# Decays inside a 32-token block stored by head, then token; norm_w moved to the gated output; the low half of the output weights made on GpSimd

## The chip, the cores and the metric

The kernel runs as one program on the 8 NeuronCores of one Trainium2 chip. Each core works by itself: core `c` has batch row `c // 2` and owns half of its 512 tokens for the last stages; nothing is exchanged. The metric is the device time in microseconds of the slowest core. Below, PE is TensorE, DVE is VectorE, ACT is ScalarE, POOL is GpSimd and SP is SyncE, whose queue issues nearly all transfers.

## The reference, cut to what matters

A decoder layer of three parts, each behind a layer norm: a state-space mixer, a quantized product that stands where cross attention would, and a top-p mixture of 8 experts. The change is in the mixer:

```python
proj = hidden_states @ in_proj_w.T                 # gate | xBC | dt
xBC  = silu(conv4(xBC) + conv_b)                   # x (64 heads of 16), B, C (128 states)
dt   = softplus(dt + dt_bias);  A = -exp(A_log)
# per head h, with c = cumsum(dt * A):
# y[t] = sum over s <= t of  (C[t].B[s]) * exp(c[t] - c[s]) * dt[s] * x[s]   + D * x[t]
hg = y * silu(gate)                                # 1024 channels
y  = hg * rsqrt(mean(hg * hg) + eps) * norm_w
x  = x + y @ out_proj_w.T                          # [512, 1024] @ [1024, 512]
```

`norm_w` multiplies a channel of `hg` before the contraction over channels; it can equally multiply the row of the output weights that belongs to that channel. The kernel holds each matrix of a large product as a high and a low bf16 half, `v = high + low`, and forms high*high + high*low + low*high.

## The kernel before, in words

The mixer goes in eight groups `q` of 8 heads (128 channels). The loop `for i in TURN` (i from -1 to 8) is written once for each engine, with `n = i + 1`, `c = i + 2`, `y = i - 1`: in one turn the engines work on four groups at different ages. All order is by hand: each engine's program order, and counting semaphores.

The sum over `s <= t` is split by distance. Pairs in different 128-token tiles go through a state (`sa`, `state(n, k)`, lines 949 to 957, with `decay` on POOL, line 557, and matmuls at lines 1429 and 1438); pairs in different 64- and 32-token parts of a tile through matmuls at lines 1450 and 1453 (bank 3, counted by `lnd`); pairs inside a 32-token block through explicit decays. These last are what the change's first part is about:

- `difference(c)`, POOL, line 578: `eb = cB - c32` for 8 heads, 4 tiles, 32 target tokens; 1024 values on each of 128 partitions (the source token). `cB` and `c32` have the head innermost; `eb` is stored `(x t h)`, head innermost as well. It waits for `cin` (ACT's `conv_in` of this turn), and, before it overwrites the buffer of two groups ago, for `placed` of that buffer's two units: all their transfers have landed.
- ACT, lines 727 and 728: Relu and Exp over the 1024 values, with a table load.
- `mask(n)`, DVE, line 937: two multiplications of 512 values each with `gm32` (B.C of the block, masked), `gm32` broadcast over the innermost heads. Each counts up `prd`.
- SP, line 484: for each half ("unit" u = 2n, 2n+1), four transfers of 64 KB put the 32 x 32 blocks on the diagonal of `placed_m[u % 3]`, which is zero elsewhere. Ahead of these in the turn SP issues `decays_in` (line 427), and `wout_in` (line 413).
- PE, line 1466, in the next turn: 32 f32 matmuls (64 records), weights 128 x 32 (`xp`), moving operand `placed_m[..][:, x_, :, 2p+a]`: 128 columns, one of every 8 f32 values, so 32 bytes apart. Four of them go side by side, to four 32-row groups of bank 7.

PE's order in a turn: four transposes (line 1408), the projection `proj` (12 matmuls of 128 x 512, lines 1310 to 1312), lines 1429, 1438, 1450, 1453, 1466, the `gate` projection (12 more at lines 1310 to 1312). DVE's order: lines 970, 980, 988, 991, 995, 954, the convolution `conv` (line 890, three instructions), 1012, 1016, 1020, 1024 (the gated output `h`, counted by `yd`), 957, the two masks 937, 957, 1032, 1035. ACT's: 727, 728, `conv_in` 675, `conv_out` 684, then 738 (`hth = h`, bf16), 740 (square), 743 (`wout_h = wst * norm_w`, bf16), and `gate_silu` 721. POOL's: `to_end` twice (line 562, counted by `x64d`, `x32d`), `decay` 557, `difference` 578, `decay` 557, the sum of squares 604.

The second part of the change touches lines 738, 743, 1032 (`htl = h - hth`) and 1035 (`wout_l = wst * norm_w - wout_h`, counted by `wout_low`, for which `wout_in` on SP and the output projection `out_proj` on PE wait).

After the loop come the last output projections, the quantized part and the experts. In turn 6 SP issues the first two expert weights, `weights(0)` and `weights(1)` (line 438), right behind `decays_in`; ACT converts them (`weight_high`, line 647) ahead of line 738 of turn 7.

Of the kernel before, what the change touches and what calls it, by code (L numbers as in the profile page):

```python
# [7 lines left out]
ALU = mybir.AluOpType  # L8
# [4 lines left out]
P = 128  # L13
# [15 lines left out]
BL = 32  # L29
# [47 lines left out]
def decoder_layer(nc, x, guw, guwT, dnw, dnwT, winT, conv_w, conv_b, dt_bias, a_log, d_skip,  # L77
                  norm_w, woutT, rwT, sel, gateT, upT, downT, cums, spread, out):
    with ExitStack() as ctx:
# [61 lines left out]
        placed_m = [v.rearrange("p (x t h) -> p x t h", x=2, h=QH) for v in units]  # L141
# [261 lines left out]
        def _(sp):  # L403
# [50 lines left out]
            for i in TURN:  # L454
                n, y = i + 1, i - 1
                if 1 <= n < NX:
                    if n >= 3:
                        sp.wait_ge(yd, n - 2)
                    decays_in(n)
                if i == 0:  # L460
                    sp.wait_ge(subd, 2)
                    cums_in(2)
                if i == 1:
                    sp.wait_ge(subd, 4)
                    cums_in(3)
                if i == 3:
                    sp.wait_ge(subd, 6)
                    sp.dma_start(xc, x).then_inc(ld_res, 16)
                if 1 <= n < NX - 1:
                    wout_in(n + 1)  # L470
                if i == 6:
                    sp.wait_ge(subd, NX)
                    weights(0)
                    weights(1)
                for u in (2 * n, 2 * n + 1) if 0 <= n < NX else ():
                    if u < 3:
                        sp.wait_ge(s_zero, u + 2)
                    sp.wait_ge(prd, u + 1)
                    if u >= 3:
                        sp.wait_ge(ind, u - 2)  # L480
                    v = eb[n % 2].rearrange("p (y x n) -> p y x n", y=2, x=2)[:, u % 2]
                    for j in range(NB):
                        r = slice(j * BL, (j + 1) * BL)
                        sp.dma_start(placed_m[u % 3][r, :, r].rearrange("p x t h -> p x (t h)"), v[r]  # L484
                                     ).then_inc(placed[u % 3], 16)
# [24 lines left out]
        def _(pool):  # L510
# [58 lines left out]
            def difference(c):  # L569
# [4 lines left out]
                if c >= 2:  # L574
# [4 lines left out]
                    eb[c % 2].rearrange("p (x t h) -> p x t h", x=TT, h=QH),  # L579
# [7 lines left out]
            for i in TURN:  # L587
# [11 lines left out]
                if 0 <= n < NX:  # L599
                    decay(n, 2)  # L600
                if 0 <= y < NX - 1:
# [19 lines left out]
        def _(act):  # L621
# [101 lines left out]
            for i in TURN:  # L723
# [12 lines left out]
                if 0 <= y:  # L736
                    act.wait_ge(yd, y + 1)
                    nc.scalar.activation(hth[:, y, :], hg[y % 2], ACT.Copy).then_inc(hid, 1)
                    act.wait_ge(sqa, y + 1)
                    nc.scalar.activation(sqb, hg[y % 2], ACT.Square).then_inc(sqd, 1)  # L740
                if 0 <= n < NX:
                    act.wait_ge(ld_wout[n % 2], 16 * (n // 2 + 1))
                    nc.scalar.activation(wout_h[:, n, :], wst[:, n % 2], ACT.Identity,
                                         scale=nw[:, n:n + 1]).then_inc(wout_high, 1)
# [90 lines left out]
        def _(dve):  # L835
# [95 lines left out]
            def mask(n):  # L931
# [3 lines left out]
                for half in range(2):  # L935
                    v = eb[n % 2][:, half * 512:(half + 1) * 512].rearrange("p (x h) -> p x h", h=QH)
                    nc.vector.tensor_tensor(
                        v, v, gm32[:, 2 * half:2 * half + 2].rearrange("p x t -> p (x t)").unsqueeze(2
                                                                      ).to_broadcast([P, 2 * BL, QH]),
# [19 lines left out]
            for i in TURN:  # L959
# [70 lines left out]
                if y >= 0:  # L1030
                    dve.wait_ge(hid, y + 1)
                    nc.vector.tensor_tensor(htl[:, y, :], h, hth[:, y, :], ALU.subtract).then_inc(lod, 1)
                if 0 <= n < NX:
                    dve.wait_ge(wout_high, n + 1)
                    nc.vector.scalar_tensor_tensor(out=wout_l[:, n, :], in0=wst[:, n % 2], scalar=nw[:, n:n + 1],
                                                   in1=wout_h[:, n, :], op0=ALU.mult,
                                                   op1=ALU.subtract).then_inc(wout_low, 1)
# [270 lines left out]
        def _(pe):  # L1308
# [89 lines left out]
            for i in TURN:  # L1398
# [57 lines left out]
                if 0 <= i < NX:  # L1456
                    for half in range(2):
                        u = 2 * i + half
                        pe.wait_ge(placed[u % 3], 64 * (u // 3 + 1))
                        for x_ in range(2):  # L1460
                            tt = 2 * half + x_
                            for a in range(2):
                                for p in range(4):
# [3 lines left out]
                                                           placed_m[u % 3][:, x_, :, 2 * p + a],  # L1467
# [221 lines left out]
```

## Time and profile before

| | us |
|---|---|
| median of 3 runs | 487.62 |
| their range | 486.53 to 513.18 |
| span of the profiled execution, slowest core | 485.8 |
| spans of the 8 cores in it | 480.4 to 485.8 |
| mixer loop in it, about | 37 to 160 |
| experts in it, from about | 222 |

The span runs from the first to the last instruction of the slowest core (core 1); the median is 1.8 us above it. In the rows, a line such as "L1466 PE MATMUL out<-in ... x64" is a group of instructions of line 1466: start, time from the first start to the last end, engine, line, operation, tiles, shape, count. Brackets give the idle time of the engine just before it and what ended it. PE's records overlap, since matmuls are pipelined: rates are read from start to start. Granted clock 1.00 is 2.4 GHz, 0.50 is 1.2 GHz.

### The profile page before, as it was taken

Reading aid. Unit: us, or ns where it says so; the run is one execution under the profiler, and the core shown is the slowest. Engines: PE = TensorE matmul, PEld = TensorE weight load, DVE = VectorE, ACT = ScalarE, POOL = GpSimd, SP = SyncE. Lnnn points to the kernel's source line nnn. Section 1 sums busy time; section 2 is a strip of 40 time slices with the busy share of each in tenths; the row PEclk is TensorE's granted clock in tenths of the full one; section 3 lists DMA queues with packets and bytes.
Section 4 is the critical chain, followed back from the end, with each engine's and each line's share of the span. In section 5 each row is a group of like instructions: output and inputs, shape, how many; then the busy total and the mean of one; then the engine's idle time right before and its main releaser. Section 6 shows DMA issues by size and latency. Waiting matters only on the chain.

```text
span 485.8 us, 9509 instructions; the slowest of 8 cores (480.4 to 485.8 us)
## 1 busy us (share of the span) xinstructions
PE 436.9 (90%) x3320; PEld 304.6 (63%) x3320; DVE 337.5 (69%) x512; ACT 242.2 (50%) x325; POOL 90.6 (19%) x100
## 2 busy tenths in 40 slices
PE   0798799999999937757999999999999999999997
PEld 0556666666665525333985885867858678587683
DVE  2678958888888888886486685683875748748131
ACT  1579636655552533752465663563553636636020
POOL 5355634554531003012600000000000000000000
PEclk9899699999999967958999999999999999999999
DMA  5977577353466942010687478475594774843001
GB/s 129 279 211 162 112 164 161 97 180 96 97 144 197 304 160 86 3 44 1 210 268 240 151 228 263 154 230 169 160 291 124 247 221 134 279 130 110 2 1 43
DMA packets 59775, 76.23 MB, mean 157 GB/s; under 512 B 6544, under 2 KB 43920, under 8 KB 59344
## 3 DMA queue, kind: packets, MB, share of 16 engines
q1 hardware_dynamic: 58576, 75.51, 53.6%
q8 instruction: 27, 0.44, 0.4%
q10 hardware_dynamic: 1152, 0.12, 0.2%
q14 instruction: 20, 0.16, 0.1%
HBM read 70.50 MB, written 0.92 MB: 147 GB/s over the span
## 4 chain that ended last, share of the span: by engine, by line
PE 66%; DVE 12%; issue 8%; ACT 6%; POOL 2%; DMA 2%; SPq 1%; DVEq 1%; POOLq 0%; ACTq 0%
PE ps L1310 19%; PE ps L1311 19%; PE ps L1312 19%; PE ps L1466 3%; DMA spread_c<-in_upT 2%; PE ps L1450 1%; PE ps L1453 1%; SPq L484 1%; POOL xs L562 1%; DVE win L944 1%; PE ps L1557 1%; DVE wsc L1140 1%; ACT decays L727 1%; DVE cacc L890 1%; PE ps L1438 1%
## 5 line engine op out<-in xcount | busy, mean ns | idle before, releaser
L1310 PE MATMUL ps<-bT,win 128*128 128x256 bf16 x256 | 69.8, 273 | 1.0 <-DVE cT L1238 1.0
L1311 PE MATMUL ps<-cT,win 128*128 128x256 bf16 x256 | 69.8, 273 | 0.0
L1312 PE MATMUL ps<-bT,workb 128*128 128x256 bf16 x256 | 69.8, 273 | 0.0
L1312 PE MATMUL ps<-bT,win 128*128 128x256 bf16 x256 | 69.8, 273 | 0.0
L1310 PE MATMUL ps<-bT,worka 128*128 128x256 bf16 x256 | 69.8, 273 | 0.0
L1311 PE MATMUL ps<-cT,worka 128*128 128x256 bf16 x256 | 69.8, 273 | 0.0
L1290 DVE TENSOR_TENSOR gs<-cacc,ps 128x512 f32<-128x512 f32 x32 | 21.9, 683 | 55.4 <-ACT cacc L825 55.2
L825 ACT ACTIVATE cacc<-ps 128x512 f32<-128x512 f32 x32 | 18.8, 588 | 62.6 <-PE ps L1312 62.6
L817 ACT ACTIVATE xn<-gs 128x512 bf16<-128x512 f32 x32 | 20.1, 629 | 59.8 <-DVE gs L1290 57.5
L1293 DVE TENSOR_TENSOR spread_c<-gs,xn 128x512 bf16<-128x512 f32 x32 | 23.3, 728 | 27.0 <-ACT xn L817 27.0
L1273 DVE TENSOR_TENSOR workb<-room,worka 128x1024 bf16<-128x1024 f32 x32 | 37.4, 1221 | 2.8 <-ACT worka L647 2.8
L647 ACT ACTIVATE worka<-room 128x1024 bf16<-128x1024 f32 x32 | 31.4, 1040 | 0.0
L1466 PE MATMUL ps<-room,worka 128*32 128x128 f32 x512 | 31.3, 412 | 0.0
L1273 DVE TENSOR_TENSOR win<-room,win 128x1024 bf16<-128x1024 f32 x24 | 28.1, 1221 | 2.3 <-ACT win L647 2.3
L647 ACT ACTIVATE win<-room 128x1024 bf16<-128x1024 f32 x28 | 27.7, 1041 | 2.7 <-DMA room<-in_gateT 2.2
L1310 PE MATMUL ps<-xn,win 128*128 128x512 bf16 x72 | 28.1, 390 | 0.4 <-ACT gs L721 0.4
L1310 PEld LDWEIGHTS ps<-bT,win 128*128 128x128 bf16 x256 | 25.1, 98 | 4.7 <-issue 1.5
L1311 PE MATMUL ps<-xn,win 128*128 128x512 bf16 x72 | 28.0, 389 | 0.0
L1312 PE MATMUL ps<-xn,win 128*128 128x512 bf16 x72 | 27.8, 386 | 0.0
L1310 PEld LDWEIGHTS ps<-bT,worka 128*128 128x128 bf16 x256 | 25.1, 98 | 3.3
L1311 PEld LDWEIGHTS ps<-cT,worka 128*128 128x128 bf16 x256 | 25.1, 98 | 3.3
L1311 PEld LDWEIGHTS ps<-cT,win 128*128 128x128 bf16 x256 | 25.0, 98 | 3.2
(274 smaller groups left out, 979.1 us busy)
## 6 DMA issues: line engine op xcount, KB each, us to landing
room<-in_downT SPq DMA_DIRECT2D x32, 512.0 KB, 5.3
room<-in_gateT SPq DMA_DIRECT2D x30, 512.0 KB, 5.2
room<-in_upT SPq DMA_DIRECT2D x30, 512.0 KB, 5.4
room<-in_winT SPq DMA_DIRECT2D x4, 1024.0 KB, 14.3
spread_c<-cums SPq DMA_DIRECT2D x16, 256.0 KB, 5.3
room<-decays SPq DMA_DIRECT2D x64, 64.0 KB, 2.5
et<-spread SPq DMA_DIRECT2D x8, 448.0 KB
wst<-in_woutT SPq DMA_DIRECT2D x8, 256.0 KB, 6.9
```

Of the source, the lines that this page charges most:

```text
L484: sp.dma_start(placed_m[u % 3][r, :, r].rearrange("p x t h -> p x (t h)"), v[r]).then_inc(placed[u % 3], 16)
L562: nc.gpsimd.tensor_tensor(dst.rearrange("p t c -> p (t c)").rearrange("p (n a d) -> p n a d", a=2, d=HD), xp[q % 2][:, :, 0::2, :], factor ...
L647: nc.scalar.activation(place(guh, dnh, e, n), stage(m), ACT.Copy).then_inc(w_high, 1)
L817: nc.scalar.activation(hhi[:, e % 2, 2 * c:2 * c + 2].rearrange("p c t -> p (c t)"), hf[:, u % 2], ACT.Copy).then_inc(h_high, 1)
L825: nc.scalar.activation(sgl[:, u % 2], ps[:, u % 2], ACT.Silu).then_inc(silu_done, 1)
L1273: nc.vector.tensor_tensor(place(gul, dnl, e, n), stage(m), place(guh, dnh, e, n), ALU.subtract).then_inc(w_low, 1)
L1290: nc.vector.tensor_tensor(hf[:, u % 2], sgl[:, u % 2], ps[:, 2 + u % 2], ALU.mult).then_inc(h_done, 1)
L1293: nc.vector.tensor_tensor(hlo[:, e % 2, v].rearrange("p c t -> p (c t)"), hf[:, u % 2], hhi[:, e % 2, v].rearrange("p c t -> p (c t)"), AL ...
L1310: nc.tensor.matmul(dst, wh, mh, start=first, stop=False)
L1311: nc.tensor.matmul(dst, wh, ml, start=False, stop=False)
L1312: return nc.tensor.matmul(dst, wl, mh, start=False, stop=last)
L1466: ins = nc.tensor.matmul(ps[r, 7, tt * P:(tt + 1) * P], head, placed_m[u % 3][:, x_, :, 2 * p + a], start=(a == 0), stop=(a == 1))
```

## The change

Three edits:

1. `eb` is stored `(x h t)` in place of `(x t h)`: head, then token. `difference` still reads its inputs with the head innermost, so it writes values 32 apart (128 bytes). `mask` now runs over (2, 8 heads, 32 tokens) with `gm32` broadcast over the heads in the middle. The transfers have the same shape and size. `placed_m` becomes `(x j h t)`, so that PE's moving operand is four runs of 32 adjacent values in place of 128 values 32 bytes apart.
2. `norm_w` multiplies `h` and not the weights: line 738 becomes Identity with the scale `nw`, line 743 a plain Copy of `wst`; line 1032 becomes one scalar_tensor_tensor, `h * nw - hth`.
3. Line 1035 goes from DVE. POOL makes `wout_l = wst - wout_h` with a tensor_tensor behind the second `decay` and ahead of the sum of squares, after a wait for `wout_high`.

```diff
-        placed_m = [v.rearrange("p (x t h) -> p x t h", x=2, h=QH) for v in units]
+        placed_m = [v.rearrange("p (x j h t) -> p x j h t", x=2, j=NB, h=QH) for v in units]
@@ SP
-                        sp.dma_start(placed_m[u % 3][r, :, r].rearrange("p x t h -> p x (t h)"), v[r]
+                        sp.dma_start(placed_m[u % 3][r, :, j].rearrange("p x h t -> p x (h t)"), v[r]
                                      ).then_inc(placed[u % 3], 16)
@@ POOL, difference(c)
                 nc.gpsimd.tensor_tensor(
-                    eb[c % 2].rearrange("p (x t h) -> p x t h", x=TT, h=QH),
+                    eb[c % 2].rearrange("p (x h t) -> p x t h", x=TT, h=QH),
                     cB[(c // 2) % 2].rearrange("p (x t) h -> p x t h", x=TT)[:, :, :, h],
                     c32[:, c // 2, :, h].unsqueeze(2).to_broadcast([P, TT, BL, QH]), ALU.subtract).then_inc(subd, 1)
@@ POOL, the turn
                 if 0 <= n < NX:
                     decay(n, 2)
+                if 0 <= n < NX:
+                    pool.wait_ge(wout_high, n + 1)
+                    nc.gpsimd.tensor_tensor(wout_l[:, n, :], wst[:, n % 2], wout_h[:, n, :],
+                                            ALU.subtract).then_inc(wout_low, 1)
                 if 0 <= y < NX - 1:
@@ ACT, the turn
-                    nc.scalar.activation(hth[:, y, :], hg[y % 2], ACT.Copy).then_inc(hid, 1)
+                    nc.scalar.activation(hth[:, y, :], hg[y % 2], ACT.Identity, scale=nw[:, y:y + 1]).then_inc(hid, 1)
...
-                    nc.scalar.activation(wout_h[:, n, :], wst[:, n % 2], ACT.Identity,
-                                         scale=nw[:, n:n + 1]).then_inc(wout_high, 1)
+                    nc.scalar.activation(wout_h[:, n, :], wst[:, n % 2], ACT.Copy).then_inc(wout_high, 1)
@@ DVE, mask(n)
-                    v = eb[n % 2][:, half * 512:(half + 1) * 512].rearrange("p (x h) -> p x h", h=QH)
+                    v = eb[n % 2][:, half * 512:(half + 1) * 512].rearrange("p (x h t) -> p x h t", x=2, h=QH)
                     nc.vector.tensor_tensor(
-                        v, v, gm32[:, 2 * half:2 * half + 2].rearrange("p x t -> p (x t)").unsqueeze(2
-                                                                      ).to_broadcast([P, 2 * BL, QH]),
+                        v, v, gm32[:, 2 * half:2 * half + 2].unsqueeze(2).to_broadcast([P, 2, QH, BL]),
                         ALU.mult).then_inc(prd, 1)
@@ DVE, the turn
                 if y >= 0:
                     dve.wait_ge(hid, y + 1)
-                    nc.vector.tensor_tensor(htl[:, y, :], h, hth[:, y, :], ALU.subtract).then_inc(lod, 1)
-                if 0 <= n < NX:
-                    dve.wait_ge(wout_high, n + 1)
-                    nc.vector.scalar_tensor_tensor(out=wout_l[:, n, :], in0=wst[:, n % 2], scalar=nw[:, n:n + 1],
-                                                   in1=wout_h[:, n, :], op0=ALU.mult,
-                                                   op1=ALU.subtract).then_inc(wout_low, 1)
+                    nc.vector.scalar_tensor_tensor(out=htl[:, y, :], in0=h, scalar=nw[:, y:y + 1], in1=hth[:, y, :],
+                                                   op0=ALU.mult, op1=ALU.subtract).then_inc(lod, 1)
@@ PE, line 1466
                                     ins = nc.tensor.matmul(ps[r, 7, tt * P:(tt + 1) * P], head,
-                                                           placed_m[u % 3][:, x_, :, 2 * p + a],
+                                                           placed_m[u % 3][:, x_, :, 2 * p + a, :],
                                                            start=(a == 0), stop=(a == 1))
```

## Rows read from the trace of the kernel before

**Rows 1.** The page's first line.

```profile
span 485.8 us, 9509 instructions; the slowest of 8 cores (480.4 to 485.8 us)
```

**Rows 2.** A window, core 1: stretch, length, busy us (records) PE, PEld, DVE, ACT, POOL; clock, DMA, GB/s.

```profile
106.82:120.27 13.45, 13.20 (x121) 8.41 (x120) 11.87 (x20) 7.95 (x11) 6.84 (x6) 1.00 0.38 96
```

**Rows 3.** Timeline of PE through the turn of group 5.

```profile
105.97 0.60 PE L1408 MATMUL ps<-ident,worka 128*128 128x128 f32 x4
106.41 0.38 PE L1310 MATMUL ps<-xn,win 128*128 128x512 bf16 x1
...
110.08 0.91 PE L1438 MATMUL ps<-cT,workb 128*128 128x128 f32 x6 [0.25 <-DVE workb L995]
...
112.98 3.91 PE L1466 MATMUL ps<-room,worka 128*32 128x128 f32 x64
116.82 0.39 PE L1310 MATMUL ps<-xn,win 128*128 128x512 bf16 x1
...
119.42 0.60 PE L1408 MATMUL ps<-ident,worka 128*128 128x128 f32 x4
```

**Rows 4.** Windows of line 1466 alone: length, PE busy, PEld busy, clock, DMA, GB/s.

```profile
59.20:62.00 2.80, 2.80 (x52) 2.10 (x56) 0.50 1.04 155
99.60:102.40 2.80, 2.80 (x52) 1.75 (x56) 1.00 0.47 81
```

**Rows 5.** Timeline of PE in the product for `dt`, early in the kernel.

```profile
20.35 0.19 PE L1310 MATMUL ps<-win,xn 128*128 128x64 bf16 x1
20.38 0.19 PE L1311 MATMUL ps<-win,xn 128*128 128x64 bf16 x1
```

**Rows 6.** Timeline of DVE through the same turn.

```profile
106.82 0.69 DVE L970 TENSOR_TENSOR worka<-ps,dt 128x512 f32<-128x512 f32 x1 [0.37 <-PE ps L1408]
...
113.34 0.92 DVE L1012 TENSOR_TENSOR workb<-workb,et 128x384 f32<-128x384 f32 x1
114.44 0.43 DVE L1016 TENSOR_TENSOR workb<-workb,et 128x256 f32<-128x256 f32 x1 [0.17 <-DVE workb L1012]
...
116.37 1.49 DVE L937 TENSOR_TENSOR decays<-decays,workb 128x512 f32<-128x512 f32 x2
...
117.99 1.55 DVE L1032 TENSOR_TENSOR room<-workb,room 128x512 bf16<-128x512 f32 x1
119.47 0.74 DVE L1035 SCALAR_TENSOR_TENSOR wout<-wst,nw,wout 128x512 bf16<-128x512 f32 x1
120.27 0.69 DVE L970 TENSOR_TENSOR worka<-ps,dt 128x512 f32<-128x512 f32 x1
```

**Rows 7.** Timeline of POOL, a turn earlier and this one.

```profile
84.49 2.35 POOL L578 TENSOR_TENSOR decays<-spread_c,worka 128x1024 f32<-128x1024 f32 x1 [0.55 <-DMA room<-decays]
...
111.49 2.36 POOL L578 TENSOR_TENSOR decays<-spread_c,worka 128x1024 f32<-128x1024 f32 x1 [0.64 <-ACT cacc L675]
...
117.71 1.28 POOL L604 TENSOR_TENSOR workb<-workb,worka 128x512 f32<-128x512 f32 x1 [0.39 <-ACT worka L740]
```

**Rows 8.** Instructions of one line: count, ns min/median/max; one group of POOL's lines.

```profile
L578 POOL TENSOR_TENSOR decays<-spread_c,worka x8: 2324/2350/2361, 38.8 to 124.9; 128x1024 f32<-128x1024 f32 x8
L937 DVE TENSOR_TENSOR decays<-decays,workb x16: 677/788/2594, 45.2 to 140.9; 128x512 f32<-128x512 f32 x16
L617 POOL TENSOR_TENSOR win<-room,win 128x1024 bf16<-128x1024 f32 x4 | 8.5, 2128 | 68.1 <-PE ps L1509 48.7 <-DVE spread_c L1233 16.2 <-DVE wsc L1141 3.2
```

**Rows 9.** SP's issues in two turns; then transfers' median us from issue to landing.

```profile
103.44 5.86 SPq L484 DMA_DIRECT2D room<-decays  x8
...
130.63 5.12 SPq L484 DMA_DIRECT2D room<-decays  x8
...
room<-decays SPq DMA_DIRECT2D x14, 64.0 KB, 2.0
```

**Rows 10.** The chain that ended last: start, us, what.

```profile
51.02 4.13 POOL xs L562 x2
...
137.14 11.23 DMA spread_c<-in_upT
```

## The prediction, made before the change was run

> **What bounds the kernel now.** I read the spans of the cores first (core 1 is the slowest, the others within 1.2%), then the windows of single turns of the mixer loop, then the timelines of PE, DVE, POOL and SP through one turn, and last the chain of waits. The profiled execution has a span of 485.8 us [rows 1]; the median of the runs is 487.62, so 1.8 lies around it, and I carry every difference over to the median.
>
> In the loop a turn takes 13.45 us, and PE is busy for 13.20 of it, DVE for 11.87 [rows 2]. PE's own order closes the turn [rows 3]: transposes at 105.97, the state matmuls at 110.08 behind a short wait for DVE, line 1466 at 112.98, the gate at 116.82, the next transposes at 119.42. Line 1466 takes 112.98 to 116.82, 3.84 us; all the rest is 9.61. DVE follows the transposes by 0.85 (L970 at 106.82 and again at 120.27) and has nearly no air of its own: from L1032 on it is late, and L970 starts right behind L1035 [rows 6]. So PE sets the turn now and others stand close behind it. The edit acts on the loop alone; from 160 on the work is the same.
>
> **Part 1: PE reads runs of 32 values.** Line 1466 sends 64 records, four side by side, 16 rounds in 3.84 us, 0.24 a round. Other f32 records with 128 columns on this PE cost 0.11 each: four transposes from 105.97 to 106.41 [rows 3]. And the round does not care about the clock: 52 records start in 2.80 us at 1.2 GHz and as many at 2.4 GHz [rows 4]. The array would be twice as slow at the lower clock, so at full clock something else holds the round, and reading 128 values at 32 bytes' distance is what this line alone does. No row has the new form. Lower bound: the densest stream in the trace starts a matmul with its own weights each 0.03 us [rows 5], so a round of four costs at least 0.12, 16 of them 1.9. Upper bound: no change, 3.84. I take 1.9, as the rate at half clock fits a limit outside the array, and the nearest rows of plain f32 records give 0.11. PE's turn would be 9.61 + 1.9 = 11.5.
>
> **Parts 2 and 3 on ACT and DVE.** ACT swaps which of two 512-value instructions has a scale: the sum stays, line 738 ends under 0.1 later. L1032 becomes a scalar_tensor_tensor, whose price L1035 shows with the same operand types: 0.74. Before, L1032 took 1.55 for a 0.7 job, because POOL's L604 ran from 117.71 to 118.99 [rows 6, 7]; a DVE instruction with two SBUF inputs waits while POOL's runs (one mask took 2594 ns for a median of 788 [rows 8]). POOL now waits for line 743 there, starts about 118.3, and DVE's is ahead of it. So DVE loses 0.8 at L1032 and 0.8 with L1035: 13.45 - 1.6 = 11.9 a turn, if nothing new comes. The masks keep 0.7 each: their broadcast operand cost nothing before (minimum 677 [rows 8]) and is read in runs now.
>
> **POOL.** The new instruction is half of L617, with the same types: 2128 / 2 = 1.06 [rows 8], behind L743. POOL was idle from 118.99 on until L970 of the next turn had ended, at 120.96 [rows 6, 7], as L562 waits for it, so 1.1 more is covered in an old turn; in a shorter one it costs at most 0.1. SP's next `wout_in` waits for it, half a turn later. `difference` now writes values 128 bytes apart. No row shows a stepped write on POOL. From below: nothing, 2.35 as now [rows 8], since 2.3 ns a value for two inputs may hide a write. From above: the write is paid in full beside the reads, twice 2.35, 4.7. I take 2.45, near the row, and keep 3.3 for the range.
>
> A sentence of the Trainium skill speaks against this: "GPSIMD Engine Reference", section on performance pitfalls for Q7 kernels, says that reading SBUF with a step over 8 bytes costs about 2.9 cycles a value against 1.9. If a stepped write were charged likewise, at that page's 1.2 GHz, an estimate by it is 0.85 us more on `difference`, so 3.2; the sum would be about 489. No run here shows it yet.
>
> **What is late next.** With PE at 11.5 and DVE at 11.9, a ring that had 0.6 us of slack closes the turn. Follow it from the end of `difference`, 113.85. DVE's L1012 has two SBUF inputs and was held until then (0.92 us for a 0.6 job), L1016 starts at 114.44, the mask at 116.37, its first half ends 0.7 later, SP begins 0.15 after that [rows 6, 7]: 3.35 in all. SP issues eight transfers, one after the other, in 5.12 to 5.86; the last of them starts 0.6 before that end, 4.5 to 5.3 after the first, and lands 2.0 later [rows 9]. Only then may `difference` of the next turn start, as it writes the buffer those transfers read, 0.15 later, and it takes 2.35. One turn shows that wait in the open: L578 at 84.49 was released by the transfer [rows 7]. Sum: 3.35 + 4.9 + 2.0 + 0.15 + 2.35 = 12.75, between 12.4 and 13.1. In a turn of 12.8 `difference` starts 5.5 us behind L970, and L1012, which wants to start about 6.2 behind it, is held again, so the ring keeps itself closed; DVE's 11.9 is not reached. A turn falls from 13.45 to 12.8, by 0.65, not by the 1.9 that PE gains.
>
> **The sum.** The loop matters up to the masks of group 6, since SP issues the experts' first weights behind these, and that transfer takes 11.23 us on the chain [rows 10]; PE's further gains lie beside it. First turns: one L1035 stands right ahead of L970 and of the POOL pair on the chain at 51.02 [rows 10], 0.7 gone, of which I count 0.6; the first line 1466 runs at 1.2 GHz up to 62 of its 59.2 to 63.1 [rows 4] and gains on the last 1.1 only, 0.5. The turn that already waited for the transfer at 84.49 gains nothing; the three turns behind it 0.65 each, 2.0. Together 3.1. Against that: five `difference`s at 0.1 each, 0.5, and in the tail lines 738 and 1032 twice, 0.2. Net -2.4: 487.62 - 2.4 = 485.2.
>
> **Rivals.**
>
> A, forecast: line 1466 falls to about 1.9, the ring of `difference`, masks, SP and landings closes the turn at 12.8. 485.2, with 482.5 to 487 from the ring's bounds (three turns by 0.35) and from `difference`. For it: every piece is a row. Against: the ring's slack is a small difference of sums.
>
> B: line 1466 is slow because four f32 streams run side by side, not by the step. PE stays at 13.45, DVE's 1.6 turn into idle time ahead of L970. Only the 0.6 of the first turns remains: 487.0. For it: no other line runs four f32 column groups. Against: 0.11 a record elsewhere.
>
> C: the ring does not hold. SP's issues shrink a little and `difference` slips behind L1012 without stopping DVE, so that the turn is DVE's 11.9. From L970 at 66.5 to that at 120.3 there are four turns at 1.55, 6.2, and 1.1 from the first: 7.3 less 0.2 is -7.1, 480.5. Against: POOL's 2.35 must find a place between DVE's instructions with two SBUF inputs, and held one for 2594 ns [rows 8].
>
> D, the other side: the stepped write makes `difference` slow. It lies on the ring, so each 0.1 adds 0.1 to a turn, in five places. At 2.35 + 0.58 = 2.93 it eats the 2.9 that are left without my 0.5; at 3.3 the sum is -2.9 + 4.75 = +1.9, 489.5; at 4.7, +8.9, 496.5. For it: the only edit whose price no row bounds tightly. Against: POOL at 2.3 ns a value is slow enough to hide much.
>
> **How the numbers follow.** Chances: A 0.42, B 0.16, C 0.17, D 0.25. The predicted time is A's. The range takes C's value with 1 us below it, and D up to about 3.5 us over no change: 479.5 to 491.0. It leaves out C's and D's outer parts, under 0.2 in all. About 2% is what a measurement of this kernel can tell from no change: 9.75 us. Faster by that much needs C with PE's 11.5 besides, 0.05; slower needs `difference` at 2.35 + (9.75 + 2.9) / 5 = 4.9, 0.04; the rest, 0.91, within.
>
> **What would show it.** Step by step: line 1466's 64 records in 1.9 to 2.2 us (B if 3.8). L578's duration: 2.35 to 2.6 (D if 2.9 or more). L970 to L970 in the middle turns: 12.8 (C if 11.9, B if 13.45). L578 released by "DMA room<-decays" in every middle turn, and L1012 long (up to 2.3 us) ahead of it being done; PE idle ahead of its state matmuls or transposes. L1032 at 0.74, L1035 gone, POOL's new line at about 1.06. The transfer of the first expert weights issued about 2.5 us earlier than 137.1. The prediction falls most easily on L578's duration.

## The result, and the profile after

The changed kernel takes 485.52 us (median), the kernel before 487.59 beside it: a ratio of 0.9956, with a 95% interval of 0.9942 to 0.9970, so 2.1 us less: clear of 1, and far under 2%. In some executions the cores of one die get a lower clock and take some per cent longer; all ratios and intervals, and all means and medians from here on, leave these out, so that e3's median is 482.18, where the recorded texts of later runs have 483.3 with two of them counted. The profiled execution's own time is 486.32, its slowest core spans 484.8, against 485.8 in [rows 1]. But that is the slowest of eight cores. The mean of the eight spans (below: the mean core) fell from 483.5 to 480.3, by 3.1, while the slowest core's fell from 486.0 to 484.0: the cores lie 7.6 apart now and lay 5.2 apart before.

The page's first line, after:

```profile
span 484.8 us, 9509 instructions; the slowest of 8 cores (475.8 to 484.8 us)
```

Line numbers behind the change: 1466 is now 1464, 1450 is 1448, 1408 is 1406, 970 is 972, 1012 is 1014, 1016 is 1018, 937 is 940, 1032 is 1034, 743 is 747, 604 is 608, the new POOL instruction is line 603; 578, 484, 423, 427 and 413 stay.

Line 1464 at half clock and at full clock, in two turns of core 0, PE's timeline (it answers to line 1466 in [rows 3]):

```profile
95.85 3.49 PE L1464 MATMUL ps<-room,worka 128*32 128x128 f32 x64
...
109.09 1.95 PE L1464 MATMUL ps<-room,worka 128*32 128x128 f32 x64
```

POOL's two lines on the slowest core, core 7 (count, ns minimum, median, maximum; L578 as in [rows 8]):

```profile
L578 POOL TENSOR_TENSOR decays<-spread_c,worka x8: 2356/2366/2858, 39.6 to 124.9; 128x1024 f32<-128x1024 f32 x8
L603 POOL TENSOR_TENSOR wout<-wst,wout x8: 1147/1480/1600, 48.5 to 140.9; 128x512 bf16<-128x512 f32 x8
```

So line 1464 fell from 3.91 to 1.95 at full clock, tails counted, and `difference` costs what it cost at the median; single ones take up to 2.86 (before, up to 2.84, on core 7). Now the turns of the slowest core and of core 0. Windows by turn, columns as in [rows 2]; first core 7, then core 0:

```profile
62.45:76.95 14.50, 11.93 (x116) 8.19 (x114) 12.48 (x19) 6.93 (x10) 9.52 (x8) 0.88 0.51 138
76.95:93.62 16.67, 14.12 (x121) 9.74 (x120) 12.68 (x19) 8.24 (x12) 9.05 (x8) 0.80 0.77 169
93.62:105.15 11.53, 11.28 (x122) 7.94 (x121) 10.01 (x18) 8.18 (x12) 5.94 (x6) 1.00 0.48 152
105.15:118.52 13.37, 12.64 (x128) 8.57 (x127) 11.88 (x19) 8.14 (x11) 8.20 (x8) 1.00 0.38 103
```

```profile
89.14:102.72 13.58, 11.41 (x113) 8.43 (x113) 11.82 (x19) 8.15 (x11) 8.88 (x8) 0.87 0.48 129
102.72:115.62 12.90, 12.33 (x126) 8.50 (x126) 11.38 (x18) 8.17 (x12) 7.91 (x8) 1.00 0.53 143
115.62:128.04 12.42, 9.93 (x113) 7.00 (x112) 10.87 (x19) 8.11 (x11) 8.19 (x8) 1.00 0.39 103
```

Before, each of these is 13.45 at a clock of 1.00 [rows 2], but for one or two early ones: every core had at least one of 14.6 to 16.3, starting between 46 and 77 us. Now the turns from 62 us on are mostly of four kinds: 12.1 to 13.1, 13.4 to 13.7, 11.53 (mostly behind a long one), and on six of the eight cores a turn of 14.48 to 16.67 between 62 and 94 us (on a seventh one of 15.32 from 47 us on).

**The ring, piece by piece.** The ring is the loop of waits from `difference` by way of the masks, SP's issues and the landings to the next `difference`. Core 0, the turn at 102.72; DVE, then POOL, then SP:

```profile
109.25 1.99 DVE L1014 TENSOR_TENSOR workb<-workb,et 128x384 f32<-128x384 f32 x1
...
113.35 1.50 DVE L940 TENSOR_TENSOR decays<-decays,workb 128x512 f32<-128x512 f32 x2
```

```profile
95.60 2.78 POOL L578 TENSOR_TENSOR decays<-spread_c,worka 128x1024 f32<-128x1024 f32 x1 [1.74 <-DMA room<-decays]
...
108.46 2.36 POOL L578 TENSOR_TENSOR decays<-spread_c,worka 128x1024 f32<-128x1024 f32 x1 [1.30 <-DMA room<-decays]
...
120.89 2.36 POOL L578 TENSOR_TENSOR decays<-spread_c,worka 128x1024 f32<-128x1024 f32 x1 [0.55 <-DMA room<-decays]
```

```profile
114.17 5.18 SPq L484 DMA_DIRECT2D room<-decays  x8
```

`difference` runs 108.46 to 110.82 and holds L1014, 1.99 for a 0.55 job. The masks start 2.53 later, SP 0.82 after them, its last issue 4.58 after its first (5.18 less 0.6), and the next `difference` 2.14 after that: 2.36 + 2.53 + 0.82 + 4.58 + 2.14 = 12.43, from 108.46 to 120.89. The forecast had 2.35 + (3.35) + 4.9 + 2.15 = 12.75, and core 0's last three rounds are 12.66, 12.86 and 12.43. All three `difference`s wait for "DMA room<-decays". Here the ring is what was forecast. It doesn't close every turn: on five of the eight cores (1, 2, 4, 6 and 7) one of the later `difference`s was released by ACT's line 679.

**The long turn.** Core 7 again: PE, then SP, then DVE, then the chain of waits.

```profile
82.08 1.10 PE L1451 MATMUL ps<-workb,xs 128*128 128x64 f32 x8
85.49 3.64 PE L1464 MATMUL ps<-room,worka 128*32 128x128 f32 x64 [2.31 <-DMA room<-decays]
92.77 0.60 PE L1406 MATMUL ps<-ident,worka 128*128 128x128 f32 x4
```

```profile
66.79 0.63 SPq L427 DMA_DIRECT2D et<-spread  x1
73.64 4.26 SPq L423 DMA_DIRECT2D spread_c<-cums  x4
...
78.53 5.43 SPq L484 DMA_DIRECT2D room<-decays  x8
```

```profile
86.14 3.45 DVE L940 TENSOR_TENSOR decays<-decays,workb 128x512 f32<-128x512 f32 x2
...
93.62 0.69 DVE L972 TENSOR_TENSOR worka<-ps,dt 128x512 f32<-128x512 f32 x1 [2.11 <-PE ps L1406]
```

```profile
66.15 4.50 DMA room<-decays
...
80.76 4.60 DMA room<-decays
85.49 3.64 PE ps L1464 x64
...
137.17 9.64 DMA spread_c<-in_upT
```

SP stands still from 67.4 to 73.64, until `difference(3)` has ended, since the loads of the cumulative sums for groups 6 and 7 may overwrite their buffer only then; it issues that megabyte and the decays' transfers behind it, and these land after 4.60 where 2.0 is usual. PE, which spends 1.9 and not 3.84 on the line, stands before it at 83.2 and waits 2.31. In the same stretch TensorE's granted clock falls to 0.50 (from 85.5 to 91), so line 1464 takes 3.64 and the first half of the gate behind it twice its time; the next transposes come at 92.77 and DVE idles 2.11. `difference`, released late as well, ran from 86.19 to 89.05 and held the masks, which take 3.45 in place of 1.5; but PE was later still. In the loop PE now waits for landings at this line 17 times on the eight cores, 20.6 us in all; before it did once, for 0.7.

The last line of the chain shows where this execution's gain on the slowest core lies. The first expert weights are issued at 137.17, and were at 137.14 on the slowest core before [rows 10]: not earlier at all. The transfer took 9.64 in place of 11.23, so it landed 1.6 earlier, and the span is 1.0 less. What made the transfer shorter is not shown.

### The profile page after: what moved, and what is told of

It reads as the page before. It is cut to its first block, busy times and chain, and to the rows that moved or that the text cites. A ratio compares the mean times of both kernels' runs of the same rounds, so it can differ in the third digit from the quotient of the medians.

```text
span 484.8 us, 9509 instructions; the slowest of 8 cores (475.8 to 484.8 us)
## 1 busy us (share of the span) xinstructions
PE 425.3 (88%) x3320; PEld 300.6 (62%) x3320; DVE 334.0 (69%) x504; ACT 242.1 (50%) x325; POOL 99.6 (21%) x108
## 4 chain that ended last, share of the span: by engine, by line
PE 59%; DVE 12%; DMA 8%; issue 8%; ACT 5%; SPq 4%; POOL 3%; DVEq 0%; POOLq 0%; ACTq 0%
PE ps L1308 18%; PE ps L1309 18%; PE ps L1310 18%; DMA cums<-worka 2%; SPq L484 2%; DMA et<-spread 2%; DMA spread_c<-in_upT 2%; DMA room<-decays 2%; SPq L423 1%; PE ps L1464 1%; DVE cacc L893 1%; DVE workb L1014 1%; PE ps L1555 1%; DVE wsc L1138 1%; DVE win L867 1%
## 5 line engine op out<-in xcount | busy, mean ns | idle before, releaser
L1308 PE MATMUL ps<-xn,win 128*128 128x512 bf16 x72 | 28.7, 398 | 2.0 <-ACT gs L725 2.0
L1309 PE MATMUL ps<-xn,win 128*128 128x512 bf16 x72 | 28.5, 396 | 0.0
L1310 PE MATMUL ps<-xn,win 128*128 128x512 bf16 x72 | 28.1, 391 | 0.0
L1310 PEld LDWEIGHTS ps<-bT,workb 128*128 128x128 bf16 x256 | 25.1, 98 | 2.9
```

The source lines that it names most:

```text
L1308: nc.tensor.matmul(dst, wh, mh, start=first, stop=False)
L1309: nc.tensor.matmul(dst, wh, ml, start=False, stop=False)
L1310: return nc.tensor.matmul(dst, wl, mh, start=False, stop=last)
```

## The experiments

The last two columns are means over the runs: of the eight cores' spans, and of the slowest one's.

| kernel | median us | ratio to before | interval | mean core | slowest |
|---|---|---|---|---|---|
| before | 487.4 | | | 483.5 | 486.0 |
| changed | 485.52 | 0.9956 | 0.9942 to 0.9970 | 480.3 | 484.0 |
| e1 edit 1 alone | 488.23 | 1.0016 | 0.9995 to 1.0037 | 482.6 | 486.5 |
| e2 edits 2, 3 | 486.19 | 0.9976 | 0.9963 to 0.9989 | 482.3 | 484.8 |
| e6 edits 1, 2 | 488.39 | 1.0010 | 0.9988 to 1.0032 | 482.4 | 486.4 |
| e3 third buffer | 482.18 | 0.9885 | 0.9851 to 0.9919 | 475.7 | 480.2 |
| e4 before, third buffer | 486.16 | 0.9975 | 0.9957 to 0.9993 | 482.2 | 484.7 |
| e5 longer `difference` | 490.19 | 1.0056 | 1.0036 to 1.0077 | 485.2 | 488.7 |
| e7 sums later | 488.06 | 1.0014 | 0.9996 to 1.0033 | 482.9 | 486.8 |
| e8 e3 and e7 | 487.82 | 1.0012 | 0.9998 to 1.0026 | 482.6 | 486.3 |
| e9 PE filled | 485.57 | 0.9953 | 0.9936 to 0.9970 | 480.6 | 484.2 |
| e10 sums in turn 2 | 485.46 | 0.9951 | 0.9934 to 0.9968 | 480.3 | 483.7 |
| e12 e3 and e10 | 482.72 | 0.9895 | 0.9878 to 0.9912 | 476.9 | 480.9 |
| e13 loads spread | 480.20 | 0.9856 | 0.9833 to 0.9879 | 475.6 | 478.9 |

### e1: edit 1 alone; e2: edits 2 and 3 alone

e1 is the kernel before with the four layout lines of edit 1; e2 the changed kernel with these undone:

```diff
-        placed_m = [v.rearrange("p (x j h t) -> p x j h t", x=2, j=NB, h=QH) for v in units]
+        placed_m = [v.rearrange("p (x t h) -> p x t h", x=2, h=QH) for v in units]
```

> The kernel before with the layout edit alone (eb, placed_m, mask and the moving operand as in the changed kernel; norm_w and the low half of the output weights stay as before, on DVE). Theory R (behind PE stand DVE and the ring of difference, masks, SP and landings): line 1466's 64 records take 1.9 us, but DVE keeps L1035 (0.74) and the 1.55 us of L1032, so its turn is 11.9 + 1.6 = 13.5 and takes PE's place; only the first turn gains. About 487.0, within 1 us of 487.6. Rival P (PE's shorter line 1466 is all that made the changed kernel faster): as fast as the changed kernel, 485.5.

> The changed kernel with the layout edit undone (head innermost again, PE reads 32 bytes apart); norm_w on the gated output and the low half on POOL stay. Theory R: PE keeps line 1466 at 3.84 us and its turn of 13.45; DVE's 1.6 us go into idle time ahead of L970. Only what stood ahead of the loop goes: 487.0. Rival D2 (DVE is what sets the turns, PE only seems to): the turns shorten without the layout, 485.5 or less.

e1: 488.23, where 487.0 was expected: the slowest core no faster, the mean core 0.8 faster. The line takes 1.95 there, so it is the layout that halves it, and PE's gain alone is worth nothing to the metric. e2: line 1465 keeps its 3.91, middle turns stay 13.45, and 486.19 lies between the two expectations:

```profile
96.95 3.91 PE L1465 MATMUL ps<-room,worka 128*32 128x128 f32 x64
```

The 1.6 us a turn off DVE is worth 1.2 there in all, more than the 0.6 that the prediction's rival B gave it. In e1 the cores lie 8.3 apart, in e2 5.2: the scatter comes with edit 1. Windows of the longest turn of e1's core 7 and of the next one:

```profile
79.35:95.59 16.24, 14.01 (x111) 10.64 (x111) 13.27 (x21) 6.77 (x10) 6.89 (x6) 0.68 0.70 146
95.59:108.60 13.01, 12.77 (x128) 8.61 (x127) 11.49 (x19) 9.58 (x13) 6.84 (x6) 1.00 0.47 151
```

In the first, DVE's timeline has this:

```profile
87.48 3.46 DVE L937 TENSOR_TENSOR decays<-decays,workb 128x512 f32<-128x512 f32 x2
```

`difference` ran from 88.00 to 90.39, between the two masks: the second mask waited for it, and SP's second four transfers for the mask. PE was busy for 14.01 of the turn at a mean clock of 0.68, and DVE waited 1.95 for its transposes at the end.

### e6: edit 3 alone undone

```diff
+ DVE behind line 1032
+                if 0 <= n < NX:
+                    dve.wait_ge(wout_high, n + 1)
+                    nc.vector.tensor_tensor(wout_l[:, n, :], wst[:, n % 2], wout_h[:, n, :], ALU.subtract).then_inc(wout_low, 1)
```

> The changed kernel with the low half of the output weights back on DVE, behind line 1032, as wst - wout_h (edit 3 alone undone). DVE gets about 0.75 us more in each turn, POOL loses its 1.1 to 1.5. If the ring closes the turns, DVE has that much air and only the 0.6 ahead of the loop comes back: 486.1. If DVE's own work closes those turns that take 11.5 us, each of two or three of them gets 0.8 longer as well: 487.5 to 488. If POOL's new instruction itself held DVE's line 1032 and the masks, the time falls instead: 484.5.

488.39: 2.9 more than the changed kernel, on the mean core 2.1 more, at the upper end of what was expected if DVE's own work closes turns. So with edit 1 in place DVE has no air. The two profiled executions show a part of it: the last four turns average 13.37 against the changed kernel's 13.17, and the mean spans are 481.7 and 481.0; where in the others the rest goes is not shown. Two of DVE's instructions stand ahead of line 968, core 0:

```profile
103.16 1.64 DVE L1030 SCALAR_TENSOR_TENSOR room<-workb,nw,room 128x512 bf16<-128x512 f32 x1
104.73 0.68 DVE L1034 TENSOR_TENSOR wout<-wst,wout 128x512 bf16<-128x512 f32 x1
105.33 0.68 DVE L968 TENSOR_TENSOR worka<-ps,dt 128x512 f32<-128x512 f32 x1
```

L1030 takes 1.64 again, behind POOL's sum of squares, as L1032 did in [rows 6]. In the changed kernel the POOL instruction there starts just behind DVE's, and it is POOL's that waits: 1.48 for a 1.15 job. Edit 3 thus gives DVE 1.6 a turn, half of it by the order in which the two meet.

### e3 and e4: a third buffer for the decays

`difference` waits for the landings of three groups ago. e3 is the changed kernel with it, e4 the kernel before with it (every other `eb[... % 2]` becomes `% 3` as well):

```diff
-        eb = [decays[:, b] for b in range(2)]
+        eb = [decays[:, 0], decays[:, 1], workb[:, 2944:3968]]
@@ difference(c)
-                if c >= 2:
-                    for u in (2 * c - 4, 2 * c - 3):
+                if c == 2:
+                    pool.wait_ge(sp_w, 16)
+                if c >= 3:
+                    for u in (2 * c - 6, 2 * c - 5):
```

> The changed kernel with a third buffer for the decays (1024 columns of workb that are free once the spread table has been written out), so that difference waits for the landings of three groups ago, not two. Theory R: the ring is open, L578 no longer waits for DMA room<-decays, it starts at ACT's conv_in again, and DVE's L1014 is held less; turns go from a mean of 13.4 to about 12.0 to 12.4, five of them: 5 us off, about 480.5. Rival L (the landings bind PE itself, which waits for placed at line 1464, or the port between POOL and DVE is full whatever the order): no change beyond 1 us, 485.

> The kernel before with the same third buffer and nothing else. Theory R: PE closes the turn there at 13.45, the ring has 0.6 us of slack and is not needed: 487.6, unchanged within 0.5. Rival (the buffer helps by itself, for instance in the turn that waited for the transfer at 84.49): 1 to 2 us faster.

e3: 482.18, 3.3 less than the changed kernel, and on the mean core 4.7 less. On core 5 the turns are 11.5 to 12:

```profile
88.36:100.18 11.82, 11.29 (x121) 7.93 (x120) 10.22 (x18) 8.24 (x12) 8.13 (x8) 1.00 0.45 107
100.18:112.00 11.82, 11.28 (x121) 7.91 (x120) 10.23 (x18) 7.95 (x11) 8.13 (x8) 1.00 0.71 196
```

The ring is gone, and with it most of what held the turn. The kernel before gains 1.2 by the same edit, where nothing was expected, in its early turns; its middle turns stay 13.45. So on the mean core the ring costs the changed kernel four times what it costs the one before (4.7 and 1.2). The 480.5 expected of e3 was missed: a turn of 13.2 to 15.9 that starts between 60 and 75 us stays on five cores, the longest on the slowest. Core 7, PE's timeline:

```profile
81.37 1.08 PE L1466 MATMUL ps<-room,worka 128*32 128x128 f32 x32 [1.58 <-DMA room<-workb]
83.35 1.94 PE L1466 MATMUL ps<-room,worka 128*32 128x128 f32 x32 [0.90 <-DMA room<-workb]
88.57 0.60 PE L1408 MATMUL ps<-ident,worka 128*128 128x128 f32 x4
```

PE waits for both units, the clock falls to 0.50 after the first, and it is 88.57 before the next transposes come.

### e5: half of `difference` once more

```diff
+                if c >= 2:
+                    nc.gpsimd.tensor_tensor(eb[c % 2]...[:, 0:2], cB...[:, 0:2, :, h], c32[:, c // 2, 0:2, h]..., ALU.subtract).then_inc(again, 1)
+                    pool.wait_ge(again, c - 1)
```

> The changed kernel, in which POOL computes half of the `difference` (tiles 0 and 1) once more ahead of the whole one, in the six turns from group 2 on: about 1.3 us of POOL work more in the place where the forecast's ring runs, nothing else. If the ring of `difference`, masks, SP's issues and landings closes the turns, each of the six gets 1.0 to 1.3 us longer: 485.5 + 6 to 8 = 491.5 to 493.5. If the turns are closed elsewhere (PE's or DVE's own work, landings in one early turn), the 1.3 falls into POOL's idle time: 485.5 to 487.

490.19, 4.7 more for six times 1.4 (1.27 and the step to the next), a slope of 0.56 and not 1, between the 491.5 to 493.5 of a rigid ring and the 485.5 to 487 of none. POOL on core 6:

```profile
94.27 1.29 POOL L580 TENSOR_TENSOR decays<-spread_c,worka 128x512 f32<-128x512 f32 x1 [1.67 <-DMA room<-decays]
95.69 2.50 POOL L585 TENSOR_TENSOR decays<-spread_c,worka 128x1024 f32<-128x1024 f32 x1
...
107.56 1.27 POOL L580 TENSOR_TENSOR decays<-spread_c,worka 128x512 f32<-128x512 f32 x1 [0.58 <-DMA room<-decays]
```

One round takes 13.29, not 12.8 + 1.4. `difference` is on the path, as rival D supposed, but the ring gives way: the later it ends, the later is the DVE instruction that it holds, and the less of DVE's work lies between its end and the masks: they start 1.79 after it here, 2.53 on core 0 above.

### e7, e8, e10, e12, e13: when the loads go

e7 puts the loads of the sums for groups 4 to 7 behind the decays' transfers in turns 0 and 1; e8 does it with the third buffer:

```diff
-                if i == 0:
-                    sp.wait_ge(subd, 2)
-                    cums_in(2)
-                if i == 1:
-                    sp.wait_ge(subd, 4)
-                    cums_in(3)
@@ behind the transfers of the units
+                if i in (0, 1):
+                    sp.wait_ge(subd, 2 * i + 2)
+                    cums_in(i + 2)
```

> The changed kernel, in which SP issues the loads of the cumulative sums for groups 4 to 7 (four of 256 KB each, in turns 0 and 1) behind the eight transfers of the decays and no longer ahead of them. If these loads are what makes the landings of one early turn late (4.5 us and more where 2.0 is usual), the turn of 14.5 to 16.7 us and PE's waits for landings in it go, and the rest of the turns stay 11.5 to 13.6: 485.5 - 2 = 483.5. If the long turn comes of something else, it stays: 485 to 486.

> The changed kernel with both: a third buffer for the decays, so that `difference` no longer waits for the transfers of the turn before, and the loads of the cumulative sums behind the eight transfers. If the ring and the late landings of an early turn are all that keeps the loop from DVE's and PE's own 11.5 to 11.9 us a turn, every turn from the third on takes 11.5 to 12 and the time is 483.3 - 2 to 3 = 480 to 481.5. If the late landings are not due to those loads, it stays where the third buffer alone brought it: 483.

Both expectations fell: 488.06 and 487.82, e8 5.6 worse than e3. A turn of 15.6 to 22.3 stands on every core. The load only changed its victim: in e7, core 0, it now goes right ahead of the next turn's `et`, for which DVE waits, and PE for DVE:

```profile
80.51 0.69 DVE L987 TENSOR_TENSOR et<-et,ps 128x512 f32<-128x512 f32 x1 [4.79 <-DMA et<-spread]
```

```profile
82.57 1.62 PE L1433 MATMUL ps<-cT,workb 128*128 128x128 f32 x6 [5.68 <-DVE workb L953]
```

e10 moves only the last megabyte, to turn 2, and e12 does so with the third buffer:

```diff
-                if i == 1:
+                if i == 2:
                     sp.wait_ge(subd, 4)
                     cums_in(3)
```

> The changed kernel, in which SP loads the cumulative sums of groups 6 and 7 (four transfers of 256 KB) at the start of turn 2 and no longer in turn 1. In turn 1 SP's queue waited for the end of `difference(3)` before these and issued the eight transfers of the decays behind them; in turn 2 nothing is waited for, and the sums are needed in turn 4. If this wait and this megabyte make the long turn, it gets shorter, by up to 3 us on the cores that have one of 15 to 16.7: about 483.5. If the landings are late for another load, or the long turn only moves one turn back: 485 to 486.

> The third buffer for the decays and the sums of groups 6 and 7 loaded in turn 2. With the third buffer alone six of eight cores still had one turn of 13.2 to 15.9 between 72 and 90 us, beside turns of 11.5 to 12. If the load in turn 1 made it, all turns from the second on take 11.5 to 12.5, but for those in which the clock falls: 483.3 - 2 = 481. If not: 483.

e10: 485.46, unchanged. The turn of 14.5 to 16.7 between 62 and 94 us is gone (14.15 is the longest there on any core), but the last turn, from 114 to 117 on, takes 15.1 to 16.2 on three, at a clock of 0.68 to 0.77. e12: 482.72, no better than e3; seven cores have their long turn of 13.9 to 14.9 a turn later. e13 splits that megabyte over turns 2 and 3 (the load in turn 1 goes) and puts the load of x in turn 5, with the third buffer:

```diff
-                if i == 3:
+                if i in (2, 3):
+                    sp.wait_ge(subd, 4)
+                    cums_in(3, (2 * i - 4, 2 * i - 3))
+                if i == 5:
                     sp.wait_ge(subd, 6)
```

> The third buffer for the decays, with the loads that share the queue spread out: of the four 256 KB loads of the cumulative sums of groups 6 and 7 two go in turn 2 and two in turn 3 (all four were in turn 1), and the load of x goes in turn 5 in place of turn 3. With all four in turn 1 (483.3) PE waited 1.6 and 0.9 for landings in a turn near 80 us on one core, and with all four in turn 2 (482.7) 1.1 in the turn after, and each time the clock fell and the turn took 14 to 16. If it is a megabyte ahead of the decays' transfers that makes them late, half a megabyte leaves them in time: no turn above 12.5 behind the second, and 480 to 481. If the transfers are late with any load beside them, one such turn stays on most cores: 482.5 to 483.5.

480.20, the fastest kernel here, by 1.4% with its interval clear of the kernel before and of the changed one. But the reason given does not hold: five cores still have a turn of 14.6 to 16.0, now the one from 61 to 77, in which PE waits for transfers issued behind the loads for groups 4 and 5. Core 0:

```profile
60.79:76.76 15.97, 12.12 (x115) 8.06 (x114) 10.25 (x19) 6.89 (x10) 9.09 (x8) 0.89 0.72 154
76.76:88.30 11.54, 11.30 (x122) 7.94 (x121) 10.02 (x19) 8.18 (x12) 5.96 (x6) 1.00 0.57 122
```

```profile
69.32 1.08 PE L1466 MATMUL ps<-room,worka 128*32 128x128 f32 x32 [2.31 <-DMA room<-decays]
```

Its mean core is that of e3 (475.6 and 475.7), and the intervals of the two overlap: that spreading the loads beats the third buffer alone is not settled. In most of the long turns of these five runs something beside or behind a megabyte is late. But not in all: core 5 of e13 has another of 15.35 us, from 88.72 on, in which PE waits for no landing. TensorE's clock is 0.50 there from 94.5 to 100, and DVE stands at the end of the turn:

```profile
104.07 0.69 DVE L974 TENSOR_TENSOR worka<-ps,dt 128x512 f32<-128x512 f32 x1 [3.46 <-PE ps L1408]
```

### e9: PE filled where it waits

`filler(i, 2)` stands ahead of PE's waits for the state and for POOL's line 562:

```diff
+            def filler(i, k):
+                if 1 <= i <= 5:
+                    for _ in range(k):
+                        nc.tensor.matmul(ps[:, 2, 0:P], ident[:], ident[:], start=True, stop=True)
```

> The changed kernel, in which PE runs four f32 matmuls of 128 columns more in each of the turns 1 to 5, two ahead of its wait for the state (line 1436 of the changed kernel) and two ahead of its wait for POOL (line 1448), into a bank that nobody reads then: 0.9 us more work where it idles for 0.4 to 2.0. The theory that now stands: in the changed kernel TensorE idles long enough in some turns that its granted clock falls to 1.2 GHz, and such a turn takes 13.6 instead of 12.4. If that is so, the turns at a mean clock of 0.87 become rare, nearly every full turn takes 12.4 to 12.6, and the time falls by about 1: 484.5. If the clock falls only as a by-product of late landings, the fills change nothing in it and cost up to 0.1 a turn: 485.5 to 486.

The clock did what the theory said: from 64 us on no core has a turn at 0.87 any more, only the long ones (15.3 to 17.9, on four cores) are still at 0.81 to 0.90. The time did not: 485.57, mean core 480.6. Core 5, two turns:

```profile
76.06:89.43 13.37, 12.38 (x130) 8.71 (x128) 11.81 (x19) 8.11 (x11) 8.47 (x8) 1.00 0.69 148
89.43:102.74 13.31, 12.36 (x130) 8.68 (x129) 11.75 (x19) 8.12 (x11) 8.21 (x8) 1.00 0.46 128
```

13.37 at full clock, with DVE busy for 11.81 of it. What closes these is DVE, which runs into `difference` with a whole instruction:

```profile
95.90 2.46 DVE L1014 TENSOR_TENSOR workb<-workb,et 128x384 f32<-128x384 f32 x1
```

2.46 for a 0.55 job. DVE's own 11.5 (its busy time and its short waits for ACT and PE) and 1.9 of holding make 13.4. When the ring lets `difference` go earlier, it overlaps the convolution, which reads PSUM, and less is held. Two full-clock turns of the changed kernel show it: on core 7 `difference` starts 6.19 behind line 972, L1014 takes 2.50 and the turn 13.37; on core 0, in the turn at 115.62, it starts 5.27 behind, L1014 takes 1.58 and the turn 12.42. So in the changed kernel the low clock of a middle turn costs the sum little: in its absence the ring and the hold take nearly as long. "Nothing" is not shown, since the filling has a price: the shortest turn takes 11.94 on five cores, where 11.53 was the shortest before it. In the long early turns the low clock does add, since there DVE waits for PE (2.11 above). With the third buffer it adds in the middle too: in e13 the turn at 88.29 of core 0 takes 13.59 at 0.87, that at 83.10 of core 4 11.98 at 1.00. The filling was not run with the third buffer.

## Why the prediction was right or wrong

The number, 485.2, is 0.3 from the measured one, and the sign and most of the mechanism hold. Some of the steps do not, and their misses partly cancel: that the number is so near is in part luck.

**Part 1, right.** Line 1464's 64 records take 1.9; rival B fell. At half clock it is 3.5 to 3.6, where the strided form took 3.9 at both clocks. The Trainium skill, "SBUF — State Buffer", section "Door 1", says of SBUF's 16-byte lines that accesses which leave the line each time pay, so that four f32 values are as far as one may step for free; the trace agrees in direction, 3.91 us at eight values' step against 1.95 at one.

**`difference`, right.** 2366 ns at the median against the 2.45 taken; D's premise fell. By the rule for reads of the Trainium skill, "GPSIMD Engine Reference", section 7, taken as a charge on writes too, an estimate was 3.2; the trace shows no such charge on a stepped write. D's price failed by itself: "each 0.1 adds 0.1 to a turn" measured 0.056 (e5).

**DVE, right in size, wrong in worth.** L1034 takes 0.74, L1035 is gone. "DVE's 11.9 is not reached" is where the step failed: e6 shows that those 1.6 are worth 2.1 to the mean core and 2.9 to the metric. The ring was taken as a chain with fixed segments, beside a DVE sum without it; in the trace they are one thing, because `difference` holds one DVE instruction for up to 2.2 (L1014 takes 2.74 at 124.99 on core 7) and the hold adds to DVE's own sum.

**POOL's new line, missed.** 1.06 forecast, 1.48 measured, 1.15 at least. It starts behind DVE's L1034 and waits for it. The Trainium skill, "SBUF — State Buffer", section "Who interferes with whom", has the later of the two wait until the earlier is done, when DVE has two SBUF inputs and POOL reads SBUF; 1.48 here, 2.46 for L1014 in e9 and 1.64 for L1030 in e6 agree. "In a shorter one it costs at most 0.1" missed too. In most turns POOL has no gap left behind the new line, so line 562 starts when the sum of squares ends and not when DVE's line 972 does, and PE waits for it. Core 7, POOL and then PE:

```profile
104.76 1.48 POOL L603 TENSOR_TENSOR wout<-wst,wout 128x512 bf16<-128x512 f32 x1 [0.94 <-ACT wout L747]
106.21 1.26 POOL L608 TENSOR_TENSOR workb<-workb,worka 128x512 f32<-128x512 f32 x1
107.44 1.05 POOL L562 TENSOR_TENSOR xs<-worka,dta 128x512 f32<-128x512 f32 x1
```

```profile
109.76 1.07 PE L1448 MATMUL ps<-workb,xs 64*128 64x64 f32 x8 [0.46 <-POOL xs L562]
```

Before, POOL idled 2.0 and more ahead of line 562 in every middle turn, and PE waited for it in the first turn alone; now PE waits for it in three to six turns on every core. These pieces stand on the chain of the slowest core. What they cost in time no run separates: e6, without the new line, is slower.

**The ring, right where it ran alone.** Core 0's three rounds are 12.43 to 12.86 against 12.8 (12.4 to 13.1). But "a turn falls from 13.45 to 12.8" holds neither for each turn nor on average: over the last four turns the eight cores average 13.17, against 13.60 before (52.67 and 54.41 for four). That is 1.7 us, where 2.0 was forecast for three.

**The first turns, under-sized and then given back.** Forecast 0.6 and 0.5, for the first turn and the first line 1466. The first turn lost 0.6 on four cores (9.2 to 8.6), but little on the others, and on core 0 it grew to 11.64: 0.1 on average. The next two took 28.92 on average before and take 27.01, 1.9 less. The step "the turn that already waited for the transfer at 84.49 gains nothing" failed on the slowest core: it went to 16.67. No term of the sum had PE waiting for the landings. With the line at 1.9, PE is through its order up to 2 us sooner and comes early for landings that it used to meet on time.

**From the masks on.** SP issues the first expert weights 2.05 us earlier, on the average of the cores (134.69 before and 132.64 now; 2.5 forecast), but not earlier on the slowest core of the two profiled executions. The last L970 comes 3.6 earlier, but 1.5 of that is no gain: with L1035 away L970 follows closer behind the masks, and SP follows the masks.

**Not in the prediction at all:** that the metric takes the slowest of eight cores, and that the change makes them unequal. Before, every core ran its middle turns at PE's 13.45, which does not vary. Now many turns are set by landings and holds, and these differ from core to core. The mean core gained 3.1; 1.1 of it is lost to the scatter. Rival C's turn of 11.8 to 12 is the usual one only with the third buffer (e3).

## What to carry to other kernels

When an engine that set the rhythm gets faster, list what its slowness used to cover, the landings that it will now be early for above all, and price each as a wait of that same engine. Count an instruction of GpSimd that reads SBUF as a piece of VectorE's own sum whenever it can meet a VectorE instruction with two SBUF inputs; a start 0.9 us later made a turn of 13.37 out of one of 12.42 here. On several cores forecast the mean and the slowest apart: here the loop that PE closed left the cores 5.2 us apart, the one that landings and holds close 7.6.

## What was not expected of the hardware

- Four f32 column-tiled streams read at a step of 32 bytes take 0.24 us a round of 128 columns at either clock; in runs of 32 values 0.12 at full clock and about 0.22 at half (3.49 and 1.95 for 16 rounds).
- Two turns of nearly the same work can get different clocks: in the changed kernel on core 0 the mean granted clock is 0.87 in the turn at 89.14 and 1.00 in the next. Four small matmuls more in a turn kept it at 1.00 (e9, PE busy for 12.4 against 11.4).
- A wait of PE for landings ahead of line 1464 often came with a fall of the clock (2.31 on core 7 here, 1.58 and 0.90 on core 7 of e3), and the turn then grew by more than the wait. It need not: on core 3 the clock stayed at 1.00 through a wait of 2.17, and that turn took 14.27, where core 7's took 16.67:

```profile
84.96 1.95 PE L1464 MATMUL ps<-room,worka 128*32 128x128 f32 x64 [2.17 <-DMA room<-decays]
```

- The eight 64 KB issues of SP take 5.1 to 6.9 us. Their landings take 2.0 us at the median in [rows 9]; the late ones on the chains of the changed kernel's cores take 4.3 to 6.5, those of core 7 (4.5 and 4.6) behind a megabyte on the same queue.
